# A transformer block in split precision: q and k stacked by DMA, modulation as row vectors, qkv two sequences ahead

### Which function is being tuned?

```python
mod = swish(c) @ w_mod + b_mod                      # (8, 6*288)
sh_msa, sc_msa, g_msa, sh_mlp, sc_mlp, g_mlp = split(mod, 6)
xn  = ln(x) * (1 + sc_msa) + sh_msa
q, k, v = heads(xn @ w_qkv + b_qkv)                 # 16 heads of 18
q, k = ln(q) * g_q, ln(k) * g_k                     # over the 18 of a head
o   = softmax(q @ k.T * 18 ** -0.5) @ v
x   = x + g_msa * (o @ w_proj + b_proj)
xn2 = ln(x) * (1 + sc_mlp) + sh_mlp
x   = x + g_mlp * (gelu(xn2 @ w1 + b1) @ w2 + b2)
```

### Which lines change?

- **q and k.** qkv is computed in two halves of 432 columns instead of three of 288. ScalarE copies q and k to SBUF, VectorE normalises them there, and TensorE transposes the plain normalised values: 12 float32 transposes per sequence, in blocks of 6 heads (108 rows). ScalarE and VectorE then form the high and low parts once, in `qk_parts`, with the gain as a scale per partition. 18 DMAs per sequence (runs of 3 KB) copy them into the stacked operand `qkT`; SyncE issues 12 of them and GpSimd 6.
- **Modulation.** Scale and shift are row vectors, written once to DRAM and loaded per sequence as broadcast rows; they are applied token-major in `ln_scale` and `ln_shift`. ScalarE and VectorE form the halves of the transposed activations straight from PSUM (`ln_high`, `ln_low`).
- **Attention output.** `o_norm` is transposed as float32 (6 transposes per sequence instead of 10 of fp32r) and split from PSUM.
- **b2.** The MLP's second bias is multiplied by the gate once and added to the residual by VectorE; the 16 matmuls for it are gone.
- **Order.** qkv runs two sequences ahead, inside attention. The modulation products yield rows instead of columns; tails and biases of the weights come ready-stacked from DRAM, in fewer loads; w2 is rounded within the first sequence instead of ahead of it. The MLP, projection, score and value products keep their shape.

```diff
+def stack_rows(engine, s_done, r, q_part, k_part):
+    for h in range(BLOCK_HEADS):                       # 6
+        at = HALF * (h % 2) + HD * r
+        src = qk_parts[HD * h:HD * (h + 1), q_part:k_part + 1:k_part - q_part, :, :]
+        engine.dma_start(qkT[at:at + HD, h // 2, :, :, :]..., src...).then_inc(s_done, 16)
 @block.sync
+def stack(n):
+    sp.wait_ge(s_qkl, BLOCKS * n + BLOCKS)
+    sp.wait_ge(s_score, UNITS * n)
+    stack_rows(sp, s_stk, 2, Q_HI, K_LO)
+    stack_rows(sp, s_stk, 1, Q_LO, K_HI)
...
+for p in range(SEQS):
+    if p >= 2:
+        load_gate2(p - 1)
+        store(p - 2)
+    if p + 4 < SEQS: load_scale(0, p + 4)              # waits for ln_shift(0, p + 3)
+    if p + 5 < SEQS: load_x(p + 5)
+    if p + 1 < SEQS:
+        stack(p + 1)
+        load_residual(p + 1); load_scale(1, p + 1); load_gated_b2(p + 1)
 @block.gpsimd
+def stack_high(n):
+    pool.wait_ge(s_qkh, BLOCKS * n + BLOCKS)
+    pool.wait_ge(s_score, UNITS * n)
+    stack_rows(pool, s_stkh, 0, Q_HI, K_HI)
+for p in range(SEQS):
+    if p + 3 < SEQS: ln_power(0, p + 3)
+    if p + 1 < SEQS: stack_high(p + 1)
     ln_power(1, p)
 @block.tensor
-def stack_transpose(q, n):      # 8 fp32r transposes, x4 per sequence
-def o_back(p, t):               # 5 fp32r transposes, x2 per sequence
+def qk_transpose(n, i):         # 4 float32 transposes, x3 per sequence
+def o_transpose(p, t):          # 3 float32 transposes, x2 per sequence
-        if i == 0:
-            nc.tensor.matmul(psum[:, t, 0:H], ones_r[:, :], b2_rows[:, :], start=True, stop=False)
+for p in range(SEQS):           # m = p - 1, ahead = p + 2 < SEQS
+    pe.wait_ge(s_stk, STACKED * (p + 1))
+    pe.wait_ge(s_stkh, STACKED_HIGH * (p + 1))
+    scores(p, 0); scores(p, 1)
+    if older: down(p - 2, MU - 1)
+    scores(p, 2); values(p, 0); scores(p, 3)
+    if ahead: qkv(p + 2, 0, 0)
+    scores(p, 4)
+    if ahead: qkv(p + 2, 0, 1)
+    values(p, 1); scores(p, 5); scores(p, 6); scores(p, 7); values(p, 2)
+    if ahead: qkv(p + 2, 1, 0)
+    values(p, 3)
+    if ahead: qkv(p + 2, 1, 1)
+    if more: qk_transpose(p + 1, 0); qk_transpose(p + 1, 1)
+    for t in range(TILES): attn_transpose(p, t)
+    if mlp: up(m, 0)
+    if more: qk_transpose(p + 1, 2)
+    o_transpose(p, 0); o_transpose(p, 1)
+    if mlp: up(m, 1)
+    project(p, 0); project(p, 1)
+    if mlp: down(m, 0); up(m, 2)
+    if p + 3 < SEQS: ln_transpose(0, p + 3)
+    if mlp: down(m, 1); up(m, 3); down(m, 2)
+    ln_transpose(1, p)
+    if mlp: up(m, 4); down(m, 3)
 @block.scalar
+for p in range(SEQS):
+    for u in range(5): exp(p, u)
+    if ahead: qkv_read(p + 2, 0)        # copy q,k; square; copy v
+    for u in range(5, UNITS): exp(p, u)
+    if more: qk_high(p + 1, 0); qk_high(p + 1, 1)
+    if ahead: qkv_read(p + 2, 1)
+    if more: qk_high(p + 1, 2)
+    o_high(p)
+    if mlp: load_table(Gelu); gelu(m, 0); gelu(m, 1)
+    if p + 3 < SEQS: ln_high(0, p + 3)
+    if mlp: gelu(m, 2); gelu(m, 3)
+    ln_high(1, p)
+    if mlp: gelu(m, 4)
```

More of the change, by code:

```diff
@@ new lines, in dit_block @@
+        attn = sb("attn", [P, GROUPS, SEQ])
+        o_norm = sb("o_norm", [P, TILES, H])
+        o_hi = sb("o_hi", [P, 2, SEQ], F32R)
+        o_lo = sb("o_lo", [P, 2, SEQ], F32R)
+        with nc.sbuf_tensor("mod_rows", [SEQS, ROWS, H], F32) as mod_rows:
+            pass
+        prob = sb("prob", [P, 4, 4 * SEQ])
+        o_tail = sb("o_tail", [STACK, SEQ], F32R)
+        x_ln = [sb(f"x_ln_{i}", [P, TILES, H]) for i in range(2)]
+        both = ("qkv", "mlp")
+        z = [sb(f"z_{n}", [P, TILES, H]) for n in both]
@@ L187, in dit_block @@
[L187 to L192, removed]
+            return 6 if u == 1 else 2 if u % 2 == 0 else 0
@@ new lines, in qkv_bank @@
+        def qkv_bank(n, t):
+            return 0 if n < 2 and t == 1 else 6
+        s_ident0, s_ident, s_const = sem("identity_zeroed"), sem("identity_ready"), sem("constants_made")
+        s_ones, s_rows1 = sem("silu_row_set"), sem("stack_rows_set")
+        s_vz, s_qkz = sem("v_padding_set"), sem("stack_shift_rows_set")
+        s_cond, s_g = sem("cond_loaded"), sem("gains_loaded")
+        s_mod1, s_mod2, s_b2 = sem("w_mod_msa_loaded"), sem("w_mod_rest_loaded"), sem("b2_loaded")
+        s_raw = {n: sem(f"{n}_loaded") for n in ("qkv", "proj", "w1")}
@@ L227, in dit_block @@
         block = ctx.enter_context(nc.Block())
[L229 to L246, removed]
+        weight_cols = {"qkv": slice(W_QKV, W_QKV + 3 * H), "proj": slice(W_PROJ, W_PROJ + H), "w1": slice(W_1, W_1 + MLP)}
@@ L280, in _ @@
+            sp.wait_ge(s_stored, 32)
+            load_scale(0, 2)
+            load_x(3)
+            stack(0)
+            load_scale(0, 3)
+            load_x(4)
+            sp.wait_ge(s_rowmm, 3)
+            load_residual(0)
+            load_scale(1, 0)
+            load_gate2(0)
+            load_gated_b2(0)
             sp.wait_ge(s_flag, 1)
             needs_shift = sp.value_load(flag[0:1, 0:1], min_val=0, max_val=1)
-            for s in (s_wproj, s_w1, s_w1tail, s_w2):
-                sp.wait_ge(s, 1)
@@ L395, in body, with mod_product @@
                 ln_power(1, p)
-                copy_mod(1, p)
-            passes(pool, body)
         @block.tensor
         def _(pe):
-            pe.wait_ge(s_silu, 1)
-            pe.wait_ge(s_modraw, 32)
-            def mod_product(dst, lhs, rhs):
+            def mod_product(dst, lhs, kind):
                 for k in range(3):
                     rows = KM + (k == 2)
-                    last = nc.tensor.matmul(dst, lhs(k, rows), rhs(k, rows), start=(k == 0), stop=(k == 2))
-                return last
@@ L424, in ln_transpose, with mod_rows_product, dense @@
-            def ln_transpose(which, n, j):
+                    last = nc.tensor.matmul(dst, lhs(k, rows), raw_mod[0:rows, k, kind * H:(kind + 1) * H],
+                                            start=(k == 0), stop=(k == 2))
+                return last
+            def mod_rows_product(kind, bank):
+                return mod_product(psum[0:SEQS, bank, 0:H], lambda k, rows: silu[0:rows, k, :], kind)
+            def dense(dst, hi, lo, tail, cols, act_moves):
+                terms = [(hi(0), w_hi[:, 0, cols]), (hi(1), w_hi[:, 1, cols]),
+                         (hi(0), w_lo[:, 0, cols]), (hi(1), w_lo[:, 1, cols]),
+                         (lo(0), w_hi[:, 0, cols]), (lo(1), w_hi[:, 1, cols]),
+                         (tail, w_tail[:, cols])]
+                for n, (a, w) in enumerate(terms):
+                    lhsT, rhs = (w, a) if act_moves else (a, w)
+                    last = nc.tensor.matmul(dst, lhsT, rhs, start=(n == 0), stop=(n == len(terms) - 1))
+                return last
@@ L467, in scores @@
+            def scores(p, u):
+                if u >= 2 and u != 3:
                     pe.wait_ge(s_exp, UNITS * p + u - 1)
@@ L563, in _ @@
-            last.then_inc(s_gatemm, 1)
-            pe.wait_ge(s_gate, 1)
-            pe.wait_ge(s_xv[0], 3)
-            pe.wait_ge(s_const, 2)
-            for n in range(4):
-                stack_transpose(0, n)
+            pe.wait_ge(s_silu, 1)
+            pe.wait_ge(s_mod1, 32)
+            for kind in range(2):
+                last = mod_product(psum[:, 4 + kind, 0:H], lambda k, rows: silu[0:rows, k, 0:1].broadcast_to((rows, P)), kind)
+            last.then_inc(s_bcmm, 1)
+            for kind in range(2):
+                last = mod_rows_product(kind, kind)
@@ new lines, in _ @@
+            last.then_inc(s_rowmm, 1)
+            pe.wait_ge(s_ident, 1)
+            ln_transpose(0, 0)
+            pe.wait_ge(s_mod2, 32)
+            pe.wait_ge(s_rows, 2)
+            for kind in range(2, 4):
+                last = mod_rows_product(kind, 2 + kind)
+            last.then_inc(s_rowmm, 1)
+            pe.wait_ge(s_w["qkv"], 1)
+            for t in range(TILES):
+                for half in range(2):
+                    qkv(0, t, half)
+            pe.wait_ge(s_rows, 3)
+            for kind in range(4, 6):
+                last = mod_rows_product(kind, kind)
@@ new lines, in _ @@
+            last.then_inc(s_rowmm, 1)
+            ln_transpose(0, 1)
+            pe.wait_ge(s_v, 1)
+            for t in range(TILES):
+                if t == 1:
+                    pe.wait_ge(s_v, 2)
+                for half in range(2):
+                    qkv(1, t, half)
+            pe.wait_ge(s_xs[0], 2)
+            for i in range(BLOCKS):
+                if i == 2:
+                    pe.wait_ge(s_qkl, 1)
+                qk_transpose(0, i)
+            pe.wait_ge(s_qkl, 3)
+            ln_transpose(0, 2)
@@ L682, in body @@
-                if prev:
-                    if more:
-                        pe.wait_ge(s_v, (p + 1) * TILES + 1)
-                    mlp(p - 1, (s_qkn, (p + 1) * TILES + 1) if more else None, between, behind, not more)
-                else:
-                    for i in range(MU - 1):
-                        behind(i)
-                if not prev:
```

(153 more changed lines are left out.)

1261 lines of the change are left out of this document (509 added, 752 removed).

### What did one profiled run look like?

The page is one execution under the profiler, slowest core; times in us unless marked ns, Lnnn a source line. Parts: engine busy times, 40 slices in busy tenths (PEclk is TensorE's granted clock), DMA queues, the critical chain, the costliest instruction groups (busy, mean ns, idle before and its releaser), DMA issues.

```text
span 360.6 us, 7676 instructions
## 1 busy us (share of the span) xinstructions
PE 319.3 (89%) x2796; PEld 281.1 (78%) x2796; DVE 275.6 (76%) x776; ACT 200.9 (56%) x326; POOL 72.6 (20%) x156
## 2 busy tenths in 40 slices
PE   0889169936999999999999999999999999879895
PEld 0878055735699969995999599959996999469895
DVE  7796985677888798879888988898889877546522
ACT  1056238334656765677567747674768476824331
POOL 1026010062007100710072007200720071000000
PEclk9999757985999999999999999999999999998999
DMA  6990002000200120013001300030101010100010
GB/s 171 268 343 21 2 5 79 4 0 22 80 1 3 51 84 3 1 36 99 2 0 31 104 2 1 16 120 2 49 2 52 2 50 2 52 0 2 2 49 33
DMA packets 12522, 16.61 MB, mean 46 GB/s; under 512 B 1489, under 2 KB 11189, under 8 KB 12482
## 3 DMA queue, kind: packets, MB, share of 16 engines
q1 hardware_dynamic: 12482, 16.08, 15.3%
HBM read 13.69 MB, written 2.38 MB: 45 GB/s over the span
## 4 chain that ended last, share of the span: by engine, by line
PE 74%; DVE 8%; issue 6%; SPq 5%; DMA 2%; ACT 2%; POOL 2%; DVEq 0%; ACTq 0%; POOLq 0%
PE psum L245 31%; PE psum L528 16%; PE psum L485 9%; PE psum L472 7%; PE psum L453 5%; PE psum L429 3%; SPq L273 2%; DMA gate<-in_b 2%; PE psum L643 2%; PE psum L498 2%; SPq L265 1%; DVE qk_sum L927 1%; PE psum L524 1%; ACT arena L759 1%; DVE kT L982 1%
## 5 line engine op out<-in xcount | busy, mean ns | idle before, releaser
L759 ACT ACTIVATE arena<-psum 128x1024 f32<-128x1024 f32 x64 | 61.7, 1025 | 8.6 <-PE psum L472 8.1
L366 POOL TENSOR_TENSOR arena<-arena,gain 128x288 f32<-128x288 f32 x16 | 12.2, 760 | 190.1 <-DVE arena L963 190.1
L774 ACT ACTIVATE arena<-psum 128x512 f32<-128x512 f32 (+1 forms) x40 | 22.1, 553 | 49.3 <-PE psum L245 49.1
L1037 DVE TENSOR_TENSOR hid_lo<-arena,hid_hi 128x512 fp32r<-128x512 f32 (+1 forms) x40 | 25.7, 644 | 27.8 <-ACT hid_hi L774 27.8
L453 PE MATMUL psum<-ident_r,qk_stack 128*128 128x128 f32 x256 | 29.8, 264 | 17.6 <-DVE qk_stack L974 11.7
L528 PE MATMUL psum<-w_hi,hid_hi 128*128 128x288 f32 x144 | 44.5, 309 | 0.0
L453 PEld LDWEIGHTS psum<-ident_r,qk_stack 128*128 128x128 f32 x256 | 27.1, 150 | 19.9 <-ACT gate_rows L797 8.1
L528 PE MATMUL psum<-w_lo,hid_hi 128*128 128x288 f32 x144 | 42.5, 295 | 0.0
L528 PE MATMUL psum<-w_hi,hid_lo 128*128 128x288 f32 x144 | 42.4, 295 | 0.0
L485 PE MATMUL psum<-arena,v_ext 128*32 128x256 f32 x512 | 34.9, 391 | 0.4 <-ACT arena L759 0.3
L245 PE MATMUL psum<-xs_hi_mlp,w_hi 128*128 128x256 f32 x144 | 29.6, 287 | 1.6 <-DVE xs_tail_mlp L913 1.6
(11 more groups left out here) (142 smaller groups left out, 794.5 us busy)
## 6 DMA issues: line engine op xcount, KB each, us to landing
x_ln<-in_x SPq DMA_DIRECT2D x8, 288.0 KB, 3.6
arena<-in_x SPq DMA_DIRECT2D x8, 288.0 KB, 3.2
out<-arena SPq DMA_DIRECT2D x8, 288.0 KB, 2.2
arena<-in_w_mod SPq DMA_DIRECT2D x1, 1296.0 KB, 12.2
arena<-in_w SPq DMA_DIRECT2D x1, 1296.0 KB
arena<-in_w SPq DMA_DIRECT2D x1, 1152.0 KB
arena<-gate_scratch SPq DMA_DIRECT2D x8, 144.0 KB, 3.5
gate<-gate_scratch SPq DMA_DIRECT2D x8, 144.0 KB, 3.2
```

Of the source, the lines that this page charges most:

```text
L366: nc.gpsimd.tensor_tensor(q_gained[:, t, :].rearrange("p (h d) -> p h d", d=HD), qk_norm[:, t, 0:H].rearrange("p (h d) -> p h d", d=HD), g ...
L759: nc.scalar.activation(prob[:, u % 4, :].rearrange("p (c n) -> p c n", c=2), psum[:, score_bank(u):score_bank(u) + 2, :], ACT.Exp).then_in ...
L774: last = nc.scalar.activation(dst[:, i % 2, 0:n], psum[:, hidden_bank[i % 2], 0:n], ACT.Gelu_apprx_tanh)
L1037: nc.vector.tensor_tensor(hid_lo[:, i % 2, 0:n], hidden[:, i % 2, 0:n], hid_hi[:, i % 2, 0:n], ALU.subtract).then_inc(s_hs, 1)
```

### What were the times without the change?

| | before |
|---|---|
| median time of 3 runs | 364.48 us |
| profiled execution: time / span | 362.46 us / 360.6 us |
| TensorE matmul busy | 319.3 us (89%), 2796 instructions |
| VectorE busy | 275.6 us (76%), 776 instructions |
| ScalarE busy | 200.9 us (56%), 326 instructions |
| GpSimd busy | 72.6 us (20%), 156 instructions |
| mean granted TensorE clock | 0.957 |
| DMA | 16.61 MB, 12522 packets |

### What happened to the run time?

Slower: a run takes 8.4% more time than it did.

The kernel became slower: 395.1 us (median of 4 runs, 394.65 to 395.69) against 364.59 us before (median of 4), a ratio of 1.084 with a 95% interval of 1.077 to 1.091. The profiled execution spans 393.1 us at a mean granted clock of 0.911; before it was 360.6 us at 0.957. In two of the experiments one execution of four was slower than the others, at a lower clock, and the medians given there are of the other three.

A forecast was written before the change was run, and what follows sets the result against it. TensorE was taken to set the pace from the second sequence on, the gain to lie at the start. Terms: -8 us start, +3 us six passes, -2 us tail, so -7 us or a little better: 355 us, between 341 and 368 us.

The forecast's parts named there:

- 3 us more in six passes: Passes from the second sequence on: each comes to some 36.8 us against 36.3 us, so six passes add 3 us.
- The start: Before the first scores: w2 load out of the way, scores at 46 us, second sequence at 80 us, 8 us earlier.
- The stack: SyncE's 12 stacking DMAs at 0.75 us each take 9 us of issue, counted against the gain at the start.
- Pass 0: First pass: scores estimated at 46 us and, for the second sequence, at 80 us.
- The steady pass: TensorE per pass: 34.4 us of work, some 36.8 us with gaps, against 36.3 us before; no gain.
- The count of transposes: TensorE per pass: transposes and two bias matmuls removed, some 3.6 us; 18 float32 transposes added, 2.0 us.
- the score product behind ScalarE's qkv read: TensorE gap in each pass: `scores(7)` waits for the sixth exponential while ScalarE reads qkv, 1.1 us.
- the first value product: TensorE gap in each pass: the first `values` waits 0.7 us for two exponentials.
- projection: TensorE gap in each pass: projection and the first `down` wait about 1 us together.
- the first MLP down product: TensorE gap in each pass: the first `down` and projection wait about 1 us together.
- The strongest way to the other side: DMA stack arrives after TensorE's MLP work runs out; passes 2 us longer, 38.8 us, 370 us total; no separate chance given.
- The drain: Tail after the last passes: another 2 us fall off.

### Why was the prediction wrong?

The prediction was 355 us, within 341 to 368, and faster; measured were 395.1 us against 364.6 us before. Its sum was 8 us less at the start, 3 us more in six passes and 2 us less in the tail, 357.5 us in all, and 355 us for a pass that might be shorter still.

**The main cause.** The loss (30.5 us in the medians, 32.5 us between the two profiled executions) lies in the fill of the pipeline. Pass p is the time from the first exponential of sequence p to that of sequence p + 1. The first exponential comes at 73.1 instead of 54.1 us, pass 0 takes 44.8 instead of 34.7 us, pass 1 40.5 instead of 35.9 us: 33.7 us together, while everything behind them nets -1.2 us. The largest part with a measured price is the stacking of q and k by DMA, 13.3 us: with 10 of SyncE's 12 stacking DMAs left out the kernel took 381.8 us. In the steady state these DMAs are covered by the MLP; in the fill little covers them, and, as an estimate, 2 MB per sequence at the 153 GB/s seen while only they move are 13 us. Before, 6.5 us lay between the last normalised q and k of sequence 0 and its first score. The other 17 us remained even when start and loop were reordered as well (381.0 us). In that run they are: first exponential 11 us later than before the change, pass 0 4.5 and pass 1 4.2 us longer, 1.5 us in passes 2 to 6 taken together, less 3.6 us in the drain. That the deeper prefetch makes the 11 us (a second qkv product and two further layer norms ahead of the first score) is read from the trace, where also the 8 stacking DMAs that were left and the rounding of w1 have a share; the rounding of w2 inside pass 0 is a candidate for the rest. No kernel with the old depth, or with w2 rounded ahead, was run, so how the 17 us divide stays open.

**The start: forecast 8 us earlier, measured 19 us later (and 29 us at sequence 1).** This is the step that failed. It took one wait of the old start, for the w2 load until 28.6 us, as what bounds it, moved it away, and added the issue of 12 DMAs. It did not walk the new order. Two lines of the kernel before and two of that after show the walk:

```profile
31.36 6.13 DVE L1133 TENSOR_TENSOR w_lo<-arena,w_hi 128x2592 fp32r<-128x2592 f32 x1 [1.60 <-ACT b_rows L792]
...
45.84 0.82 DVE L963 TENSOR_TENSOR arena<-psum,qk_rstd 128x288 f32<-128x288 f32 x2
```

```profile
40.43 1.43 DVE L862 TENSOR_TENSOR qk_norm<-qk_norm,qk_rstd 128x576 f32<-128x576 f32 x2
...
50.36 1.04 PE L411 MATMUL psum<-ident,qk_norm 128*108 128x128 f32 x8
```

Part of the gain came: VectorE's 6.1 us of w2 rounding were gone, and q and k of sequence 0 were normalised at 41.9 instead of 46.7 us. It was not more, since VectorE now waited until 34.3 us for the scale rows of sequence 1 from DRAM before it took up the square sums of sequence 0. Then TensorE made the qkv product of sequence 1, 7.5 us, before it transposed q and k of sequence 0 at 50.4 us. So the parts of q and k were ready at 56 us, where the forecast of 46 us, less 9 us of issue and some 2 of landing, needed them at 35 us. With q and k of sequence 0 put first on every engine the stack started 11 us earlier, but the first exponential came only 3.3 us earlier (390.8 us in all): it then waited for the layer norm of sequence 2, whose scale rows SyncE loads behind the stack.

**The stack: 9 us of issue plus landing.** The term was mis-sized for the fill, and for another reason than issue. Alone SyncE takes 10.0 us for twelve, near the forecast, but the first stack needed 16.7 us from first issue to first score, beside GpSimd's six. Giving GpSimd six more of SyncE's issues did not shorten it (392.5 us in all). With 18 rows per DMA the 16 DMA engines were only 49 to 53% busy during the first stack; with 16 rows they were 93 to 100% busy and the kernel took 388.6 us. That run also moves 11% fewer bytes and has shorter issues, so it does not show which of the three gave the gain.

**Pass 0: about 34 us forecast, 44.8 us measured.** The stack of sequence 1 was late: its parts were ready at 95.6 us, and its first issue on SyncE came at 104.3 us. SyncE's list puts a load that waits for the layer norm of a sequence three ahead in front of the next stack. With only these entries exchanged pass 0 fell to 38.3 us and the kernel took 388.7 us. This gain and the 13.3 us are in part the same: with the ten DMAs left out pass 0 took 39.3 us in the old order.

**The steady pass: 34.4 us of work and 36.8 us with gaps forecast, 35.3 us busy and 38.0 us measured.** The count of transposes was right: 3.7 us went and 1.9 us came, forecast 3.6 and 2.0. The idle time is 2.7 us (forecast 2.4), mostly in the places named: the score product behind ScalarE's qkv read (0.89 us), the first value product (0.38), projection (0.37) and the first MLP down product (0.50). What the forecast put at nothing is 1.1 us more in the projection and MLP products, which kept their shape, much of it at the edges of these waits. Its own terms were also added wrongly: 34.4 us with gaps of 1.1, 0.7 and 1 us make 37.2 us and not 36.8 us. With 1.7 us more per pass instead of 0.5 us, passes 2 to 5 lost 6.8 us.

**The strongest way to the other side** was that the stack arrives after TensorE has run out of MLP work in each pass, for 370 us. The direction came true and the mechanism did not: TensorE waited only 0.4 to 0.8 us for the stack in a steady pass, and with most of the stack left out that pass stayed at 38.0 us.

**The drain** was forecast 2 us shorter. It was 3.6 us shorter, and pass 6, with no qkv product left, another 4.4 us: what the deeper prefetch gives back.

**The clock.** TensorE ran at 0.50 of full speed, the lower of its two levels (1.2 GHz), from 56 to 72 us, where it was busy for 1.5 of 16.2 us. In pass 0 the mean was 0.69 (before 0.79) and in pass 1 0.90 (before 0.99). A qkv half product of 7 matmuls took 2.8 us at 77.7 us, at the lower level, and 1.6 us at 81.1 us. So part of what pass 0 and pass 1 lost is the clock, behind stretches in which TensorE waited; how much was not measured by itself.

### What carries over to other kernels?

This pipeline over 8 sequences pays its fill once, and a change that takes 1.8 us of transposes from each pass can lose that many times over there. Before moving a transfer or a product ahead, walk each engine's list from its first instruction to the first score, and ask of every entry in front of the critical one whose data it waits for. Replacing transposes on TensorE by DMAs is cheap only where other work covers their latency; taking single waits out of the fill by reordering gained between 3 and 6 us of the time each. An 11 us earlier stack gave 3 us at the first score, since the next wait in the list took the rest.

### What did the runs show of the hardware?

The lines of the stacking DMAs by tile, first the kernel after the change, then SyncE's in that with 16 rows (duration ns min/median/max, first and last start us):

```profile
L207 SPq DMA_DIRECT2D qkT<-qk_parts x96: 771/787/2748, 56.0 to 337.9; - x96
L207 POOL DMA_DIRECT2D qkT<-qk_parts x48: 498/501/693, 55.5 to 328.1; - x48
```

```profile
L207 SPq DMA_DIRECT2D qkT<-qk_parts x96: 585/595/1787, 56.2 to 328.6; - x96
```

An issue took 0.79 us on SyncE and 0.50 us on GpSimd for the same copy of 18 rows, and on SyncE 0.60 us for 16 rows. One issue on SyncE that began while GpSimd issued its six of the first stack took 2.4 us. The longest on SyncE took 2.7 us, and 3.9 us in the kernel with twelve on GpSimd. Copies within SBUF over 18 partitions reached 153 GB/s and over 16 partitions 180 GB/s, whereas the page of after has 303 GB/s in the slice of the weight loads. A store of 18 KB took 13.1 us to its end behind the weight loads on SyncE's queue. On ScalarE's own queue it was in within 6.1 us, but the load that follows it took 6.8 us while the weights came, and the rows were there 12.9 us after the store's issue at 18.2 us.
